# Context layer norm of a two-layer kernel on eight cores: token-major normalisation and TensorE transposes in place of a row broadcast through DRAM

### Which function is being tuned?

```python
# layer 0, per token: x5 are five mixes of xn and its shifted copy
a = k_t[:, :, :, None] * v_t[:, :, None, :]
out = jnp.einsum('bhk,bhkd->bhd', r_t, u * a + s)
s = a + w_t[:, :, :, None] * s            # the scan, 32 heads of 16 x 16
...                                        # head norm, gate, Wo, then ln2 and a feed-forward part
# layer 1
a = _layer_norm(audio_kv, ln_gamma, ln_beta)      # mean and variance over 512 channels of each token
K = a @ Wk.T ; V = a @ Wv.T
out = softmax(Q @ K.T * scale) @ V @ Wo.T
return hidden_states + jnp.tanh(gate) * out
```

### Which lines change?

The second copy of the context (`cT`, 2 MB) is no longer loaded and nothing goes through DRAM. VectorE takes the statistics of all eight token tiles (`bn_stats`, `bn_aggr`), behind the last mix, and normalises `ctok` with one `tensor_scalar` a tile; ScalarE computes the reciprocal roots in two groups of four between its reads of the keys. TensorE turns the normalised tiles, in eight tasks "turned" of four 128 x 128 transposes each, in the scan stage, and ScalarE applies gamma and beta while it reads PSUM. `Wv` and `Wk` are loaded ahead of `ctok`, and `Wv2` and `Wg` in the first burst of loads and no longer between the broadcasts of `v_rows`. `ctok`'s layout on the host puts tile i at tokens 128i to 128i+127.

```diff
-TASKS = [("decay", 0), ("decay", 1), ("values", 0), ("later", 0), ("later", 1), ("rows", 0),
-         ("bonus", 0), ("bonus", 1), ("bonus", 2), ("bonus", 3), ("values", 1), ("rows", 1), ("gate", 0), ...
+TASKS = [("decay", 0), ("decay", 1), ("values", 0), ("turned", 0), ("later", 0), ("turned", 1), ("later", 1), ("turned", 2), ("bonus", 0),
+         ("turned", 3), ("bonus", 1), ("rows", 0), ("bonus", 2), ("bonus", 3), ("turned", 4), ("values", 1), ("turned", 5), ("rows", 1),
+         ("turned", 6), ("gate", 0), ("turned", 7), ("gate", 1), ("keys", 0), ("rows", 2), ("keys", 1), ("gate", 2), ("total", 0),
...
-PIECES = {"decay": (1, 2), ...
+PIECES = {"turned": (1, 1), "decay": (1, 2), ...
...
@@ sync: loads
+        load_weight("Wv")
+        load_weight("Wk")
         for h in range(HALF):
             tiles = slice(h * XT, (h + 1) * XT)
             load(ctok[:, tiles, :], a["ctok"][:, tiles, :], c_loaded[h])
-        load_weight("Wv")
-        load_weight("Wk")
         load_weight("Wr")
-        for h in range(HALF):
-            load(c[:, :, h * L:(h + 1) * L], a["cT"][:, :, h * L:(h + 1) * L], con_loaded)
         load(con[:], a["consts"], con_loaded)
         load(s0[:], a["s0"], con_loaded)
+        load_weight("Wv2")
+        load_weight("Wg")
...
-        sp.wait_ge(r_filled, 1)
-        load_weight("Wv2")
-        for i in (4, 5):
+        for i in (4, 5, 6, 7):
             spread_chunk(i)
-        load_weight("Wg")
-        for i in (6, 7):
-            spread_chunk(i)
@@ scalar
-        for i in range(DVE_CTX, DVE_CTX + SUMS_EARLY):
-            sum_context(i)
...
-        act.dma_start(c_rows.rearrange("(p i) s -> p i s", p=P), c_stats[:]).then_inc(c_rows_moved, 16)
...
-            act.dma_start(c_bc[:, tokens, :], c_rows[tokens].unsqueeze(0).to_broadcast([P, L, 2])).then_inc(done, 16)
...
             act.activation(k_sb[:, m, :], bank[:, PROJ + m, 0:OWN], ACT.Copy).then_inc(k_read, 1)
+            if m in CONTEXT_LN:
+                invert_context(CONTEXT_LN[m])
...
-            act.wait_ge(c_scaled, 2 * i + 2)
-            act.activation(half(t, h), half(t, h), ACT.Identity, scale=v("ln_gamma", t), bias=v("ln_beta", t)).then_inc(c_normed, 1)
+            act.wait_ge(c_turned, i + 1)
+            act.activation(half(t, h), bank[:, fill_bank("turned", i), :], ACT.Identity, scale=v("ln_gamma", t), bias=v("ln_beta", t)).then_inc(c_normed, 1)
@@ vector
-            dve.tensor_tensor(half(t, h), half(t, h), c_bc[:, cols, 0], ALU.subtract).then_inc(c_scaled, 1)
-            dve.wait_ge(c_scaled, 2 * i + 1)
-            dve.tensor_tensor(half(t, h), half(t, h), c_bc[:, cols, 1], ALU.mult).then_inc(c_scaled, 1)
...
+        for i in range(KT):
+            count_context(i)
+            if i >= 1:
+                measure_context(i - 1)
+        measure_context(KT - 1)
+        for i in range(XT):
+            normalise_context(i)
...
+        def normalise_context(i):
+            dve.wait_ge(rstd_ready, XT + i // XT + 1)
+            dve.tensor_scalar(ctok[:, i, :], ctok[:, i, :], c_stats[:, i, 0:1], c_rstd[:, i:i + 1], ALU.subtract,
+                              ALU.mult).then_inc(c_tok_normed, 1)
@@ tensor
+        def turn_context(i, _):
+
+            h, t = i // ET, i % ET
+            b = bank_free("turned", i)
+            pe.wait_ge(c_tok_normed, (h + 1) * XT)
+            for n in range(XT):
+                ins = pe.transpose(bank[:, b, n * P:(n + 1) * P], ctok[:, h * XT + n, t * P:(t + 1) * P], ident[:])
+            ins.then_inc(c_turned, 1)
```

More of the change, by code:

```diff
@@ L115 @@
 NRS = 6
-TASKS = [("decay", 0), ("decay", 1), ("values", 0), ("later", 0), ("later", 1), ("rows", 0),
-         ("bonus", 0), ("bonus", 1), ("bonus", 2), ("bonus", 3), ("values", 1), ("rows", 1), ("gate", 0), ("gate", 1), ("keys", 0), ("rows", 2), ("keys", 1),
-         ("gate", 2), ("total", 0), ("rows", 3), ("state", 0), ("gate", 3), ("rows", 4), ("rows", 5),
+TASKS = [("decay", 0), ("decay", 1), ("values", 0), ("turned", 0), ("later", 0), ("turned", 1), ("later", 1), ("turned", 2), ("bonus", 0),
+         ("turned", 3), ("bonus", 1), ("rows", 0), ("bonus", 2), ("bonus", 3), ("turned", 4), ("values", 1), ("turned", 5), ("rows", 1),
+         ("turned", 6), ("gate", 0), ("turned", 7), ("gate", 1), ("keys", 0), ("rows", 2), ("keys", 1), ("gate", 2), ("total", 0),
+         ("rows", 3), ("state", 0), ("gate", 3), ("rows", 4), ("rows", 5),
          ("carried", 0), ("carried", 1), ("carried", 2), ("carried", 3)]
 PLACE = {task: i for i, task in enumerate(TASKS)}
-PIECES = {"decay": (1, 2), "bonus": (1, 1), "later": (2, 2), "values": (ET, 2), "gate": (ET, 1), "rows": (ET, 2), "keys": (ET, 2),
+PIECES = {"turned": (1, 1), "decay": (1, 2), "bonus": (1, 1), "later": (2, 2), "values": (ET, 2), "gate": (ET, 1), "rows": (ET, 2), "keys": (ET, 2),
           "total": (1, 3), "state": (ET, 1)}
@@ L148 @@
 N_CHUNK = ET * ND
-N_CON = 16 * (2 + HALF)
+N_CON = 16 * 2
 MASK_ROW, MAX_ROW = 3 * QUAD, 3 * QUAD + 1
@@ L161 @@
 N_PLACED = 16 * (3 * GH + 1)
-DVE_CTX = 3
-SUMS_EARLY = 2
+CONTEXT_LN = {1: 0, 2: 1}
 LORA_ACT = (2, 3)
@@ L262, in layer @@
     c_stats = at("c_stats", pX + 96, [P, KT, 2])
-    c_bc = at("c_bc", pA, [P, S2, 2])
+    c_rstd = at("c_rstd", pX + 112, [P, KT])
     lora = at("lora", pA + 2048, [P, ET, L])
@@ L317, in layer @@
     v_rows = nc.dram_tensor("v_rows", (ET, HT, ND, 4, KV), F32, kind="Internal").ap()
-    c_rows = nc.dram_tensor("c_rows", (S2, 2), F32, kind="Internal").ap()
     bank = ctx.enter_context(nc.psum_tensor("bank", [P, 8, L], F32))
@@ L333, in layer @@
     x_normed, x_turned, normed = sem("x_normed"), sem("x_turned"), sem("normed")
-    c_squares, c_rows_moved, c_bc_loaded, c_scaled, c_normed, values_filled, values_read = (sem(n) for n in (
-        "c_squares", "c_rows_moved", "c_bc_loaded", "c_scaled", "c_normed", "values_filled", "values_read"))
+    c_tok_normed, c_turned, c_normed, values_filled, values_read = (sem(n) for n in (
+        "c_tok_normed", "c_turned", "c_normed", "values_filled", "values_read"))
     centred, squared, var_filled = (sem(n) for n in ("centred", "squared", "var_filled"))
@@ L383, in layer @@
     eps = vec[:, V_EPS:V_EPS + 1]
-    C_LN, HEAD_LN, SECOND_LN = XT + 1, XT + 2, XT + 3
+    HEAD_LN, SECOND_LN = XT + HALF + 1, XT + HALF + 2
     flag = vec[:, V_FLAG:V_FLAG + 1]
@@ L485, in _ @@
             spread_chunk(i)
-        sp.wait_ge(r_filled, 1)
-        load_weight("Wv2")
-        for i in (4, 5):
+        for i in (4, 5, 6, 7):
             spread_chunk(i)
-        load_weight("Wg")
-        for i in (6, 7):
-            spread_chunk(i)
-        sp.wait_ge(c_rows_moved, 16)
+        sp.wait_ge(c_tok_normed, KT)
         load(x2[:], a["xT"], x_own_loaded)
@@ L653, in inverse_root, with invert_context @@
             act.activation(x, x, ACT.Exp, scale=-0.5).then_inc(done, 1)
[L656 to L659, removed]
+        def invert_context(h):
+            tiles = slice(h * XT, (h + 1) * XT)
+            act.wait_ge(measured, XT + (h + 1) * XT)
+            act.activation(c_rstd[:, tiles], c_stats[:, tiles, 1], ACT.Ln, bias=eps_c[:]).then_inc(logged, 1)
+            act.wait_ge(logged, XT + h + 1)
+            act.activation(c_rstd[:, tiles], c_rstd[:, tiles], ACT.Exp, scale=-0.5).then_inc(rstd_ready, 1)
         for i in (1, 3):
@@ L739, in _ @@
             act.activation(r_sb[:, m, :], bank[:, PROJ + m, 0:OWN], ACT.Copy).then_inc(r_read, 1)
-            context_of(m)
         act.preload_act_table(ACT.Tanh)
@@ L774, in _ @@
         pre_values_of(0)
+        context_of(0)
         later_of(0)
+        context_of(1)
         later_of(1)
+        context_of(2)
+        bonus_of(0)
+        context_of(3)
+        bonus_of(1)
+        value_rows_of(0)
+        bonus_of(2)
+        bonus_of(3)
         context_of(4)
+        pre_values_of(1)
         context_of(5)
-        value_rows_of(0)
-        for m in range(ET):
-            bonus_of(m)
+        value_rows_of(1)
         context_of(6)
+        gate_tanh_of(0)
         context_of(7)
-        pre_values_of(1)
-        value_rows_of(1)
-        gate_tanh_of(0)
         gate_tanh_of(1)
@@ L984, in _ @@
             mix_of(GATE, t, t, gate_mix_read)
[L986 to L991, removed]
-            dve.tensor_tensor(half(t, h), half(t, h), c_bc[:, cols, 0], ALU.subtract).then_inc(c_scaled, 1)
-            dve.wait_ge(c_scaled, 2 * i + 1)
-            dve.tensor_tensor(half(t, h), half(t, h), c_bc[:, cols, 1], ALU.mult).then_inc(c_scaled, 1)
[L996 to L999, removed]
+        dve.memset(st[:, :, :, 0:1], 0.0).then_inc(edges_set, 1)
+        for i in range(KT):
[5 more added lines that the diff above has]
+            normalise_context(i)
         dve.wait_ge(k_read, ET)
         dve.tensor_scalar(k_sb[:, :, 0:LEAD], k_sb[:, :, 0:LEAD], flag, None, ALU.mult).then_inc(k_masked, 1)
-        scale_context(ET + 1)
+        dve.wait_ge(gate_mix_read, ET)
+        dve.memset(zeros[:], 0.0).then_inc(edges_set, 1)
```

(8 more changed lines are left out.)

### Where does the old version spend its time?

How to read it: one execution, slowest core, us unless ns; L and a number is a source line. 1 busy time by engine, 2 the same in 40 slices (tenths; PEclk the granted TensorE clock), 3 DMA queues, 4 the chain that set the end, 5 groups by cost and what they waited for, 6 DMA issues and landing times.

```text
span 282.1 us, 3960 instructions; the slowest of 8 cores (277.8 to 282.1 us)
## 1 busy us (share of the span) xinstructions
PE 261.1 (93%) x1438; PEld 164.2 (58%) x1438; DVE 196.8 (70%) x351; ACT 110.0 (39%) x199; POOL 116.9 (41%) x89
## 2 busy tenths in 40 slices
PE   0599999999989959999999999999998999999995
PEld 0455578844453344634567568876645566566755
DVE  0799865999999899693435292247588576769685
ACT  1378624795420000121522433032614454547550
POOL 1002550069877966473840000400008858869000
PEclk9999999999999986999999999999998699999999
DMA  5999975899978955240401947840025640000001
GB/s 102 309 311 318 304 199 172 178 293 261 277 172 208 281 121 141 85 139 10 137 14 6 273 102 164 188 95 0 0 64 126 151 152 0 3 0 3 2 1 74
DMA packets 17523, 38.34 MB, mean 136 GB/s; under 512 B 2798, under 2 KB 4751, under 8 KB 17248
## 3 DMA queue, kind: packets, MB, share of 16 engines
q1 hardware_dynamic: 16768, 36.51, 48.2%
q10 hardware_dynamic: 736, 1.59, 2.5%
HBM read 29.87 MB, written 1.06 MB: 110 GB/s over the span
## 4 chain that ended last, share of the span: by engine, by line
PE 64%; DVE 12%; DMA 8%; POOL 7%; ACT 5%; issue 3%; DVEq 0%; POOLq 0%; ACTq 0%
PE bank L1510 10%; PE bank L1244 9%; PE bank L1463 8%; PE bank L1603 7%; PE bank L1255 5%; PE bank L1628 5%; PE bank L1648 4%; POOL rs L614 4%; PE bank L1379 2%; PE bank L1581 2%; DMA xtok<-in_xtok 2%; DMA c_rows<-c_stats 2%; DMA c_bc<-c_rows 2%; PE bank L1441 2%; PE bank L1672 2%
## 5 line engine op out<-in xcount | busy, mean ns | idle before, releaser
L1170 DVE TENSOR_REDUCE mx<-bank 128x1 f32<-128x512 f32 x64 | 41.9, 686 | 17.2 <-PE bank L1603 16.0
L614 POOL TENSOR_TENSOR rs<-st,r_sb 128x514 f32<-128x514 f32 x32 | 37.8, 1188 | 34.6 <-ACT bonus_sb L738 18.3
L886 ACT ACTIVATE pt<-bank 128x1024 f32<-128x1024 f32 x32 | 31.4, 1023 | 26.9 <-PE bank L1628 26.1
L1029 DVE TENSOR_TENSOR_SCAN st<-bank,kv 128x256 f32<-128x256 f32 x64 | 40.3, 673 | 1.3 <-POOL rs L614 1.3
L1603 PE MATMUL bank<-k_rows,q_rows 97*128 97x512 f32 x64 | 31.3, 525 | 2.2 <-DVE mt L1177 1.2
L1463 PE MATMUL bank<-w_Wv,c 128*128 128x512 f32 x64 | 32.7, 636 | 0.0
L645 POOL TENSOR_TENSOR acc<-acc,pt 128x1024 f32<-128x1024 f32 x12 | 28.6, 2385 | 4.0 <-ACT pt L886 3.3
L1510 PE MATMUL bank<-c,w_Wk 128*128 128x512 f32 x64 | 30.1, 596 | 0.0
L1019 DVE TENSOR_TENSOR kv<-vb,bank 128x512 f32<-128x512 f32 x32 | 21.8, 682 | 2.2
L1603 PEld LDWEIGHTS bank<-k_rows,q_rows 97*128 97x128 f32 x64 | 12.0, 198 | 15.0 <-issue 10.7
L1628 PE MATMUL bank<-q_rows,k_rows 98*128 98x256 f32 x128 | 19.6, 297 | 0.3 <-DMA q_rows<-mt 0.3
(11 more groups left out here) (200 smaller groups left out, 472.1 us busy)
## 6 DMA issues: line engine op xcount, KB each, us to landing
vb<-v_rows SPq DMA_DIRECT2D x16, 512.0 KB, 6.8
k_rows<-k_part SPq DMA_DIRECT2D x48, 128.0 KB
ctok<-in_ctok SPq DMA_DIRECT2D x2, 1024.0 KB, 11.6
w_Wv<-in_Wv SPq DMA_DIRECT2D x2, 1024.0 KB, 14.0
w_Wk<-in_Wk SPq DMA_DIRECT2D x2, 1024.0 KB, 13.1
c<-in_cT SPq DMA_DIRECT2D x2, 1024.0 KB, 17.2
w_Wo<-in_Wo SPq DMA_DIRECT2D x2, 1024.0 KB, 7.2
w_Wr<-in_Wr SPq DMA_DIRECT2D x1, 1024.0 KB, 19.4
```

The costliest lines, as they stand in the source:

```text
L614: pool.tensor_tensor(rs[:, u % NRS], st[:, u % 2], r_sb[:, u // NPAIR, :].unsqueeze(1).to_broadcast([P, PAIR, OWN]), ALU.mult).then_inc(rs ...
L886: act.activation(pt[step % NPT][:].rearrange("p (e j) q -> p e (j q)", e=2), bank[:, e:e + 2, :], ACT.Exp, scale=SCALE).then_inc(exp_done, 1)
L1029: ins = dve.tensor_tensor_scan(st[:, u % 2, i, 1:OWN], bank[:, WPS + m // 2, m % 2 * KV:(m % 2 + 1) * KV], kv[:, u % 2, i, :], 0.0, ALU.mu ...
L1170: dve.reduce_max(mx[:, g % 2, i % HALF, n:n + 1], bank[:, tile % 2, :], AX.X).then_inc(scores_read, 1)
```

### What were the times without the change?

| | before |
|---|---|
| time, median of 3 runs (lowest, highest) | 282.38 us (281.52, 285.26) |
| profiled execution: its own time | 283.85 us |
| profiled execution: span of its slowest core (core 4) | 282.1 us |
| spans of the eight cores | 277.8 to 282.1 us |
| mean granted TensorE clock, by core | 0.974 to 0.988 |
| busy: PE, DVE, ACT, POOL | 261.1 (93%), 196.8 (70%), 110.0 (39%), 116.9 (41%) us |

### What happened to the run time?

Faster: a run takes 1.1% less time than it did.

The changed kernel takes 279.28 us (median of 4, 278.09 to 279.71), the kernel before 282.90 us (median of 4, one of them run beside the changed kernel): ratio 0.989, 95% interval 0.984 to 0.993.

A forecast was written before the change was run, and what follows sets the result against it. The prediction took a nearly full TensorE to bound the scan stage: 8.4 us of transposes, less 3.8 of absorbed waits, less 2.5 of returned clock, about 2 us slower. It forecast 284.5 us, range 279.5 to 289.5 us.

The forecast's parts named there:

- What bounds the stage: Scan stage: TensorE nearly full, waiting only 3.8 us in all for VectorE's add; from 103 us the chain runs through TensorE alone.
- The price of the transposes: TensorE in the scan stage: 32 added transposes at 4.2 / 16 = 0.26 us each, 8.4 us more.
- the prediction's own sum: Scan stage: 8.4 us of transposes less 3.8 of waits less 2.5 of returned clock, about 2 us slower.
- The waits: TensorE in the scan stage: its waits of 0.93 and 2.85 us for VectorE's add are absorbed, 3.8 us.
- The half clock: TensorE behind the longer wait: some 3.5 us lost at half clock, of which 2.5 us counted as returned.
- VectorE's earlier start: Ahead of the scans: first product near 54 us, some 2.5 us earlier, not on the path that sets the end.
- The way to the other side: Scan stage: VectorE sets the pace, its 2.5 us head start carries through, half clock vanishes: 278.5 us; no separate chance given.

### Why was the prediction wrong?

**The main cause.** The prediction forecast 284.5 us; the kernel took 279.28 us against 282.90 (ratio 0.989, interval 0.984 to 0.993). VectorE's scans start earlier, and that is the main cause. In the scan stage (from TensorE's entry, its first matmul on `w_dec` near 56 us, to its first product with `Wo`) of the kernel before, TensorE ran ahead of VectorE, waited 2.85 us near 102 us for VectorE's second add to `att`, and ran at half clock (1.2 instead of 2.4 GHz) for 6.8 to 10.3 us on every core. In the changed kernel it doesn't wait there and keeps its full clock on seven of eight cores; the stage fell from 87.3 to 85.1 us although TensorE got more to do. VectorE starts the scans 4 us ahead of TensorE's entry instead of 0.0 to 1.7 us. With the start of the scans put off until it lay 0.8 us behind the entry, and nothing else changed, the wait was 2.36 us again, all eight cores fell to half clock and the time was 283.70 us against 283.33 of the kernel before: the whole gain gone. The 32 transposes, which make TensorE come later, are the lesser part: with the early start kept and the transposes left out the time was 278.12 us (ratio 0.982), no less of a gain than with them, and the wait 0.25 to 0.54 us. They pay only where the scans start late: 32 unread transposes put into the kernel before gave 282.30 us against 283.31, and only their places in the order, without them, 284.59.

**What bounds the stage.** The prediction held that TensorE is nearly full there and that more work on it costs time. That was right: twice the transposes made the changed kernel 2.7 us slower, at a mean core clock of 0.998.

**The price of the transposes: wrong, and it turned the sign.** 8.4 us were counted for 32 of them, 0.26 us each, from sixteen transposes of the input at the start of the kernel that took 4.2 us. Those ran at half clock. Of the kernel before, core 4, the view of their source line (duration of one in ns: least, median, most) and two rows of the timeline from 12.63 us on, a stretch without a wait:

```profile
L1315 PE MATMUL bank<-ident,xtok x16: 421/422/477, 9.7 to 13.7; 128*128 128x128 f32 x16
```

```profile
12.63 1.49 PE L1315 MATMUL bank<-ident,xtok 128*128 128x128 f32 x6
13.91 0.42 PE L1309 MATMUL bank<-ident 128*128 128x128 f32 x1
```

and the transposes of the scan stage, of the changed kernel, core 7:

```profile
L1396 PE MATMUL bank<-ident,ctok x32: 270/273/327, 62.9 to 86.6; 128*128 128x128 f32 x32
```

Six starts in 13.91 - 12.63 = 1.28 us are 0.21 us from start to start, where in the scan stage of the changed kernel four take 0.44 us, 0.11 us each. The eighteen matmuls of the same shape that follow go on at 0.21 us until 14.9 us and at 0.11 us behind it. The profile's clock digits don't show this: the record of the granted clock in this trace begins at 14.9 us, and the page counts what lies ahead of it as full. Of the 2.4 us that the sixteen took beyond 16 x 0.11, some 1.7 us are the clock's and the rest short stops between groups of four. In the scan stage 32 more transposes lengthened the stage by 3.4 us. The Trainium skill, TensorE: Matmul & The Clock Gate, section Back-to-back issue gap, takes the gap from one issue to the next as what matters in a stream; the trace agrees, with 0.11 us from start to start where one span is 0.27 us long. With 3.5 us in its place the prediction's own sum reads 3.5 - 3.8 - 2.5 = -2.8, that is 279.6 us.

**The waits.** 3.8 us of TensorE's waits for VectorE's adds were to vanish; those of 0.93 and 2.85 us did, but in the changed kernel 0.94 us came back at the third add (119.75 us) and 0.34 us for ScalarE near 67 us: 2.5 us net.

**The half clock.** Some 3.5 us were read as lost to it and 2.5 us counted as returned, as a chance. In the profiled execution 6.8 to 10.3 us at half clock, which cost 3.4 to 5.1 us, became nothing on seven cores. As the whole sum of the stage, 3.5 of work, less 2.5 of waits, less at least 3.4 of clock give -2.4 us; 87.3 - 85.1 = 2.2 us are measured.

**VectorE's earlier start: its time nearly right, its place wrong.** A start at 54 us, 2.5 us earlier, was forecast, and placed off the path because TensorE's entry into the stage wouldn't move. The entry hardly did, the start came at 51 to 52 us on seven cores (a normalising pass takes 0.48 us, not 0.7, and the broadcast values were there sooner), and it is on the path all the same, through the add: with eleven unread VectorE passes put ahead of the scans it cost 4.4 us; with eight it was 0.7 us, within the noise. The trace of the kernel before shows it already. Its chain of work that ended last runs through the two transfers of the context's statistics and VectorE's passes over the context, and from 59 us on through the scan stage's work on GpSimd and VectorE; but for 84.8 to 97.3 us it stays there until the second add hands over to TensorE (start, duration, what):

```profile
102.38 0.43 DVE att L1036
102.85 0.64 PE bank L1379 x8
```

The Trainium skill, VectorE: DVE Perf Modes, says in the section Mode 2×_2P that an fp32 `tensor_scalar` with one source in SBUF gets twice the rate and `tensor_tensor` doesn't; the trace agrees in kind, with 0.48 us a tile against about 0.67 us from start to start for each of the passes with two tensors that they replace, less than a factor of two.

**The way to the other side** that the prediction named, VectorE's head start carried through and the half clock gone, at 278.5 us, is close to what happened in its head start and its clock, though TensorE's work still counted there. It had no chance of its own (278.5 us lies within 2%), and the range ended at 279.5, above it.

**Beyond the stage** about 1 us remains. TensorE's entry comes 0.4 us earlier (55.8 against 56.2 us in the median of the cores), less than the cores differ among themselves, and the rest of the kernel is 0.5 us shorter on cores with no dip in either. Three of eight cores of the kernel before fell to half clock once more near 215 to 225 us and took 1.6 to 2.7 us longer for it; in its profiled execution no core of the changed kernel did. Both go with the old context path and not with the order of TensorE's work: of the 24 cores profiled with statistics through DRAM and the second copy loaded, six had the late dip, and those without it took 135.0 to 135.3 us behind the stage; of the 48 with the new path none had it, and all took 134.5 to 134.8 us. What in the path does it wasn't tried and stays open. The share of the lighter DMA traffic wasn't isolated either; with all of it in place and a late start the kernel was no faster than before.

### What carries over to other kernels?

Price an added TensorE instruction by the distance from start to start in a full stretch at the clock level at which it will run, not by a mean from the start of the kernel. On an engine that runs ahead of its partner in a loop, a wait costs itself and what the clock does behind it; ask for each added piece of work whether it falls into such a wait, and for each saving on the partner whether it shortens one. And before adding work to an engine to fill its gaps, start its partner earlier: of all the variants the early start with 8 transposes was the fastest (276.83 us), ahead of the same with none (278.12) and with 32 (279.28). The first two leave most or all of the context unturned, so they show prices and are no kernels to use. That a little filling pays isn't shown by them: the intervals of their two ratios overlap.

### What did the runs show of the hardware?

Nine traces of eight cores have 72 scan stages. In the 24 where TensorE waited 2.04 us or more near 102 us for VectorE's second add, half clock followed in all 24. Of the 22 with a wait of 0.25 to 1.3 us there, the clock fell behind it in 10, and of the 26 with none it fell in 6, between 100 and 115 us and mostly for 3.4 us. Cores with the same rows to a hundredth of a microsecond differ in it: with the scans started 3.1 us later, five kept full clock behind 0.67 us and three did not. The length of the wait isn't all: in the kernel before with only the new order of tasks, TensorE waited 2.3 us on six cores near 84 us too, and there the clock fell on two. Around 102 us all nine kernels have the same sixteen matmuls of one column; no run leaves them out, so their part in the fall is untested. Single profiles of one core don't show the price. The Trainium skill, TensorE: Matmul & The Clock Gate, tells under "A second HAM failure mode: psum-queue depth-cycling" that an engine that micro-idles often can swing between the two clock levels; the changed kernel with its transposes left out, whose waits were all under 1 us and whose clock fell on five cores, agrees with it.

The cores of the kernel before start their scans within 3.3 us of one another (53.2 to 56.5 us), behind a chain of two transfers through DRAM (6.57 and 6.49 us on core 4). Seven of eight of the changed kernel start within 1 us (51.2 to 52.1), but the eighth, whose broadcast values came late, at 55.95 us, and the variants with the same early path spread over 2.1 to 3.0 us. So the new path starts the scans earlier; that it starts them closer together isn't shown. The metric is the slowest core, and in the profiled execution of the changed kernel that is the late eighth.
